# A spectral weight prepared with its transforms folded by symmetry, and the work on W1 placed behind it

**Profile.** The page is one execution under the profiler, slowest core; times in us unless marked ns, Lnnn a source line. Parts: engine busy times, 40 slices in busy tenths (PEclk is TensorE's granted clock), DMA queues, the critical chain, the costliest instruction groups (busy, mean ns, idle before and its releaser), DMA issues.

```text
span 2025.0 us, 34587 instructions
## 1 busy us (share of the span) xinstructions
PE 1889.9 (93%) x12395; PEld 1188.5 (59%) x12416; DVE 1378.3 (68%) x2394; ACT 917.4 (45%) x1523; POOL 971.3 (48%) x678
## 2 busy tenths in 40 slices
PE   7887888599849999999999999999999999999999
PEld 6443344376636657575665757566575756657574
DVE  3789999778967565666666566666656666665663
ACT  3577778665644434243343424334342533424250
POOL 0687778555336435253543425354343635434361
PEclk9999999799979999999999999999999999999999
DMA  7153337379991432323142232314233232323221
GB/s 260 63 188 125 125 109 261 100 213 288 282 284 42 79 80 75 66 64 70 53 79 74 70 78 63 70 53 79 67 75 80 63 64 58 79 61 75 65 43 42
DMA packets 283004, 210.63 MB, mean 104 GB/s; under 512 B 193106, under 2 KB 227538, under 8 KB 281043
## 3 DMA queue, kind: packets, MB, share of 16 engines
q1 hardware_dynamic: 282836, 208.35, 38.0%
HBM read 103.97 MB, written 66.56 MB: 84 GB/s over the span
## 4 chain that ended last, share of the span: by engine, by line
PE 77%; DVE 10%; issue 4%; ACT 3%; DMA 2%; POOL 2%; SPq 1%; DVEq 0%; ACTq 0%; POOLq 0%
PE psum L1974 33%; PE psum L1930 29%; PE psum L1837 9%; PE psum L1888 2%; DVE bn L1248 2%; PE psum L1800 1%; PE psum L1879 1%; DVE arena L1405 1%; DVE ring L1455 1%; PE psum L1897 1%; DVE va L1241 1%; POOL arena L693 1%; DMA taps<-taps_copies 1%; DVE bn L1413 1%; ACT ring L967 1%
## 5 line engine op out<-in xcount | busy, mean ns | idle before, releaser
L1974 PE MATMUL psum<-arena 128*128 128x512 f16 x3072 | 668.3, 379 | 0.0
L1930 PE MATMUL psum<-arena 128*128 128x256 f16 x5376 | 598.1, 273 | 29.1 <-DMA arena<-taps 23.4
L1930 PEld LDWEIGHTS psum<-arena 128*128 128x128 f16 x5376 | 524.9, 98 | 105.6 <-issue 31.2
L1974 PEld LDWEIGHTS psum<-arena 128*128 128x128 f16 x3072 | 300.6, 98 | 355.6
L1837 PE MATMUL psum<-m_parts,taps 128*128 128x512 f16 x1536 | 359.0, 390 | 47.2 <-DVE taps L1377 44.2
L826 POOL TENSOR_SCALAR arena<-ring,sc 128x512 f16<-128x512 f32 x192 | 298.4, 1566 | 136.2 <-ACT ring L1091 131.1
L1837 PEld LDWEIGHTS psum<-m_parts,taps 128*128 128x128 f16 x1536 | 151.2, 100 | 228.0 <-issue 68.1
L673 POOL TENSOR_TENSOR va<-va,mhalf 128x4 f32<-128x4 f32 x47 | 48.2, 1026 | 468.7 <-DVE va L1241 468.3
L1105 ACT ACTIVATE ring<-psum 128x256 f32<-128x256 f32 x96 | 36.9, 384 | 358.3 <-PE psum L1930 347.7
L826 POOL TENSOR_SCALAR arena<-spare,sc 128x512 f16<-128x512 f32 x64 | 99.4, 1565 | 182.3 <-ACT spare L1091 180.4
L1675 DVE SCALAR_TENSOR_TENSOR arena<-ring,sc,arena 128x512 f16<-128x512 f32 x192 | 178.5, 930 | 11.8 <-POOL arena L826 11.8
(11 more groups left out here) (202 smaller groups left out, 2440.1 us busy)
## 6 DMA issues: line engine op xcount, KB each, us to landing
arena<-in_x SPq DMA_DIRECT2D x16, 1024.0 KB, 7.5
x_scratch<-arena SPq DMA_DIRECT2D x16, 1024.0 KB, 5.3
taps<-taps_copies SPq DMA_DIRECT2D x64, 256.0 KB, 4.2
y_scratch<-arena SPq DMA_DIRECT2D x32, 512.0 KB, 6.1
arena<-y_scratch SPq DMA_DIRECT2D x15, 1024.0 KB, 6.1
arena<-x_scratch SPq DMA_DIRECT2D x15, 1024.0 KB, 5.5
out<-arena SPq DMA_DIRECT2D x15, 1024.0 KB, 4.3
taps<-taps_copies SPq DMA_DIRECT2D x64, 128.0 KB, 4.5
```

What stands on the lines that cost most here:

```text
L1930: last = pe.matmul(chain(p), w1_sb[i][:, a, k, p * P:(p + 1) * P], gt[:, 4 * i + 2 * b + k, :], start=start and n == 0, stop=stop and n == ...
L1974: last = pe.matmul(bank(4 + j % 2), hid[:, a, hc, j * P:(j + 1) * P], w2_sb[:, b, hc, :], start=(p == 0 and not lower and n == 0), stop=(p ...
```

**Timings so far.**

| what | value |
| --- | --- |
| time, median of 3 runs | 2027.48 us (2026.27 to 2029.81) |
| the profiled execution: time, span | 2026.81 us, 2025.0 us |
| busy: TensorE, VectorE, GpSimd, ScalarE | 1889.9, 1378.3, 971.3, 917.4 us |
| mean granted clock of TensorE | 0.976 |
| TensorE busy, 0 to 40 us and 40 to 80 us | 31.38 us, 30.52 us |
| GpSimd busy, 70 to 80 us and 90 to 110 us | 1.13 us, 19.84 us |

**Computes.**

```python
def _L0_ffn_ref(x, w_freq_real, w_freq_imag, bias):
    w = jax.lax.complex(w_freq_real, w_freq_imag)        # 512 x 512
    x_freq = jnp.fft.fft(x, axis=-1)
    y_freq = jnp.einsum('bnd,do->bno', x_freq, w)
    y = jnp.real(jnp.fft.ifft(y_freq, axis=-1))
    return y + bias
...
x = L0_attn_x                                            # 4 x 2048 x 512
x = x + 0.5 * _L0_ffn_ref(_layernorm(x), w_real, w_imag, bias)
x = x + _L0_attn_ref(_layernorm(x), ...)                 # s4d, then gelu(g @ fc1_w.T + fc1_b) @ fc2_w.T + fc2_b
x = x + 0.5 * _L0_ffn_ref(_layernorm(x), w_real, w_imag, bias)
```

**Change tried.** The input rows 256 to 511 of `wr` and `wi` are turned about by a mirror matrix on TensorE (three products each), VectorE forms sums and differences of the two halves and folds their columns, and the first transform then runs over 256 rows and 256 columns with one extra row (`edge_re`, `edge_im`, `middle_cos`) and 20 products; the second has 20 products too. Only half of the tables is loaded. On VectorE the split of the bias moves ahead of the matrix, and the statistics of the first group, the splits of the taps and all splits of W1 go behind M's peaks; on ScalarE the sums over W1 and its scaling go behind or between the even halves of M; on GpSimd the first group's power moves ahead of the mix of W1, and the reduction of M's peak ahead of that of W1's. The products of the taps go behind the second transform.

```diff
-            for i, (dst, src) in enumerate(((wr_sb, wr), (cos_sb, cos_t), (wi_sb, wi), (sin_sb, sin_t))):
-                sp.dma_start(dst, src.rearrange("(k p) n -> p k n", p=P)).then_inc(table_loaded[i // 2], 16)
+
+            sp.dma_start(wr_sb, wr.rearrange("(k p) n -> p k n", p=P)).then_inc(table_loaded[0], 16)
+            for dst, src in ((cos_sb[:, 0:2, :], cos_t), (sin_sb, sin_t)):
+                sp.dma_start(dst, src[0:HALF_C, :].rearrange("(k p) n -> p k n", p=P)).then_inc(trig_or_copies, 16)
+            sp.dma_start(middle_cos, cos_t[HALF_C:HALF, :]).then_inc(trig_or_copies, 16)
+            sp.dma_start(wi_sb, wi.rearrange("(k p) n -> p k n", p=P)).then_inc(table_loaded[1], 16)
...
-            reduce_peaks(0)
-            reduce_peaks(1)
-            x_power(0, 0)
-            w1_mix(0)
-            reduce_peaks(2)
+            pool.memset(mirror, 0.0).then_inc(pool_set, 1)
+            pool.wait_ge(pool_set, 13)
+            pool.affine_select(out=mirror, in_=mirror, compare_op=ALU.not_equal, fill=1.0, base=-P, pattern=[[1, P]],
+                               channel_multiplier=1).then_inc(pool_set, 1)
+            pool.wait_ge(table_loaded[0], 16)
+            pool.tensor_tensor(edge_re[:, low_rest], middle_real[:, low_rest], middle_real[:, down], ALU.add).then_inc(pool_set, 1)
+            pool.wait_ge(table_loaded[1], 16)
+            pool.tensor_tensor(edge_im[:, low_rest], middle_imag[:, low_rest], middle_imag[:, down], ALU.subtract).then_inc(pool_set, 1)
 
             pool.memset(bias_rows, 0.0).then_inc(bias_ones, 1)
             pool.wait_ge(bias_ones, 1)
             for i in range(3):
                 pool.memset(bias_rows[32 * i:32 * i + 1, :], 1.0).then_inc(bias_ones, 1)
             pool.wait_ge(bias_ones, 4)
+            reduce_peaks(0)
+            reduce_peaks(1)
+            x_power(0, 0)
+            reduce_peaks(2)
+            w1_mix(0)
...
+            def column(dst, src, sign):
+                act.activation(dst[..., 0:1], src, ACT.Copy, scale=sign).then_inc(prep_a, 1)
+
+            act.wait_ge(prep_v, V["real_sum"])
+            column(re_real, real_sum[:, :, 0:1], 1.0)
+            column(im_imag, real_sum[:, :, HALF_C:HALF], -1.0)
+            column(edge_re, middle_real[:, 0:1], 1.0)
+            column(edge_im, middle_real[:, HALF_C:HALF], -1.0)
+            act.wait_ge(prep_v, V["imag_dif"])
+            column(re_imag, imag_dif[:, :, 0:1], 1.0)
+            column(im_real, imag_dif[:, :, HALF_C:HALF], 1.0)
...
-            a_first(0)
+            def column(dst, src, sign):
+                act.activation(dst[..., 0:1], src, ACT.Copy, scale=sign).then_inc(prep_a, 1)
+
+            act.wait_ge(prep_v, V["real_sum"])
+            column(re_real, real_sum[:, :, 0:1], 1.0)
+            column(im_imag, real_sum[:, :, HALF_C:HALF], -1.0)
+            column(edge_re, middle_real[:, 0:1], 1.0)
+            column(edge_im, middle_real[:, HALF_C:HALF], -1.0)
+            act.wait_ge(prep_v, V["imag_dif"])
+            column(re_imag, imag_dif[:, :, 0:1], 1.0)
+            column(im_real, imag_dif[:, :, HALF_C:HALF], 1.0)
             act.wait_ge(prep_v, V["nx"])
             act.activation(tmp_b, tmp_a, ACT.Exp).then_inc(prep_a, 1)
             act.wait_ge(prep_a, A["exp"])
             act.activation(tmp_b, tmp_b, ACT.Ln, bias=1.0).then_inc(prep_a, 1)
+            a_first(0)
...
-            w1_sum(0)
-            w1_sum(1)
-            a_first(2)
-            w1_sum(2)
-            w1_sum(3)
-            a_first(3)
...
-            act.wait_ge(prep_v, V["scales1"])
+            m_even(0)
+            m_even(1)
+            m_even(2)
+            w1_sum(0)
+            m_even(3)
+            w1_sum(1)
+            w1_sum(2)
+            w1_sum(3)
+            act.wait_ge(prep_v, V["scales2"])
             act.wait_ge(prep_a, A["sum3"])
             w1_scale(0, range(4))
-            m_even(0)
             w1_high(A11)
-            m_even(1)
             w1_high(A12)
-            m_even(2)
             w1_high(A22)
             w1_mixed_high(0, 0, S1)
-            m_even(3)
+            act.wait_ge(prep_pe, E["taps"])
...
+            def fold(dst, src, first, op, name):
+                for k in range(2):
+                    dve.wait_ge(mirrored, 1 + first + k)
+                    ins = dve.tensor_tensor(dst[:, k, :], src[:, k, :], bank(4 + first + k), op)
+                done(ins, name)
+
+            dve.wait_ge(table_loaded[0], 16)
+            fold(real_sum, wr_sb, 0, ALU.add, "real_sum")
+            fold(real_dif, wr_sb, 0, ALU.subtract, "real_dif")
+            own("real_sum")
+            done(dve.tensor_tensor(re_real[:, :, low_rest], real_sum[:, :, low_rest], real_sum[:, :, down], ALU.add),
+                 "re_real")
+            own("real_dif")
+            done(dve.tensor_tensor(im_real[:, :, low_rest], real_dif[:, :, low_rest], real_dif[:, :, down],
+                                   ALU.subtract), "im_real")
+            dve.wait_ge(table_loaded[1], 16)
+            fold(imag_dif, wi_sb, 2, ALU.subtract, "imag_dif")
+            fold(imag_sum, wi_sb, 2, ALU.add, "imag_sum")
+            own("imag_dif")
+            done(dve.tensor_tensor(re_imag[:, :, low_rest], imag_dif[:, :, low_rest], imag_dif[:, :, down], ALU.add),
+                 "re_imag")
+            own("imag_sum")
+            done(dve.tensor_tensor(im_imag[:, :, low_rest], imag_sum[:, :, low_rest], imag_sum[:, :, down],
+                                   ALU.subtract), "im_imag")
             dve.wait_ge(smalls_loaded, 16 * N_SMALLS)
             done(dve.scalar_tensor_tensor(out=tmp_a, in0=logs, scalar=-1.0, in1=logs, op0=ALU.mult, op1=ALU.min),
                  "nx")
+            done(dve.tensor_scalar(half_bias[:, :], half_bias[:, :], 0.5, None, ALU.mult), "half")
+            bias_steps = [0]
+
+            def split_bias(at, n):
+                for _ in range(n):
+                    if at.start:
+                        dve.wait_ge(bias_parted, bias_steps[0])
+                        dve.tensor_tensor(bias_rest[at, :], bias_rest[at, :], bias_parts[at, :], ALU.subtract)\
+                           .then_inc(bias_parted, 1)
+                        bias_steps[0] += 1
+                    dve.wait_ge(bias_parted, bias_steps[0])
+                    dve.tensor_copy(bias_parts[at, :], bias_rest[at, :]).then_inc(bias_parted, 1)
+                    bias_steps[0] += 1
+
+            own("half")
+            dve.tensor_copy(bias_rest, half_bias[:, :]).then_inc(bias_parted, 1)
+            bias_steps[0] += 1
+            split_bias(slice(0, P), 1)
...
+            a_transposed(1)
+            split_bias(slice(32, 64), 1)
+            split_bias(slice(64, P), 2)
...
+            m_whole(0)
+            m_whole(1)
             dve.wait_ge(peaks_reduced, 1)
...
+            m_whole(2)
+            m_whole(3)
+            x_stats(Tile(0, 0, 0, 0, 0), range(GT))
+            aggregate(0, x_bn, x_aggr, 0)
+            x_variance(0)
+            dve.wait_ge(peaks_reduced, 2)
+            done(dve.tensor_reduce(bounds[:, 2:3], peak_all[:, 5:9], AX_X, ALU.max), "bound1")
+            own("bound1")
+            exponents(1, bounds[:, 2:3], 1)
+            dve.tensor_scalar(scale(S_M), bounds[:, 4:5], 2.0 ** 14, None, ALU.mult)
+            dve.tensor_scalar(scale(C_B), bounds[:, 4:5], 2.0 ** 14 * 2 * C, None, ALU.mult)
+            done(dve.tensor_scalar(scale(C_M), bounds[:, 0:1], 2.0 ** -14 * 0.5 / C, None, ALU.mult), "scales1")
+            x_shift(0, 0)
+
+            dve.wait_ge(prep_a, A["sum3"])
+            done(dve.tensor_tensor(peak_k[:, :], peak_k[:, :], colsb[:, HC:HC + KC], ALU.mult), "pkw")
+            own("pkw")
+            done(peak_of(4, peak_k[:, :]), "peaks2")
+            own("scales1")
+            m_flat = m_parts[:, :, :, :].rearrange("p s k n -> p s (k n)")
+            m_src = m_full.rearrange("p k n -> p (k n)")
+            done(dve.tensor_scalar(m_flat[:, 0, :], m_src, scale(S_M), None, ALU.mult), "mhigh")
+            dve.wait_ge(peaks_reduced, 3)
+            exponents(1, peak_all[:, 4:5], 2)
+            dve.tensor_scalar(scale(C_W1), bounds[:, 0:1], 2.0 ** -12, None, ALU.mult)
+            done(dve.tensor_scalar(n2ws[:, :], colsb[:, HC:HC + KC], bounds[:, 4:5], 2.0 ** 12, ALU.mult, ALU.mult),
+                 "scales2")
...
             done(dve.tensor_scalar(mix_s[:, :], mix_s[:, :], scale(C_MIX), None, ALU.mult), "mixw")
-            dve.wait_ge(prep_a, A["sum3"])
-            done(dve.tensor_tensor(peak_k[:, :], peak_k[:, :], colsb[:, HC:HC + KC], ALU.mult), "pkw")
-            own("pkw")
-            done(peak_of(4, peak_k[:, :]), "peaks1")
-            a_transposed(3)
-            dve.wait_ge(peaks_reduced, 2)
-            exponents(1, peak_all[:, 4:5], 1)
-            dve.tensor_scalar(scale(C_W1), bounds[:, 0:1], 2.0 ** -12, None, ALU.mult)
-            done(dve.tensor_scalar(n2ws[:, :], colsb[:, HC:HC + KC], bounds[:, 4:5], 2.0 ** 12, ALU.mult, ALU.mult),
```

(173 more changed lines are left out.)

35 lines of the change are left out of this document (6 added, 29 removed).

**Estimate beforehand.** The prediction took GpSimd's W1 work in the preparation to set the end: first group's power near 98 us, 12 us earlier than 110.66, everything later shifted by it at unchanged pace, giving 2015.5 us, range 2007 to 2024.

**Effect.** The edit cost 1.4% of the run time.

The changed kernel took 2059.12 us (median of six runs, 2050.99 to 2060.96) where the kernel before took 2028.55 us on the same chip (six runs, 2026.27 to 2029.94). The ratio is 1.0142, with a 95% interval of 1.0119 to 1.0164: slower by about 30 us, where about 12 us less was forecast. The profiled execution took 2059.24 us with a span of 2057.4 us, 32.4 us longer than the span before.

The account below looks back on a forecast made before the run.

Parts of the forecast that it names:

- After it the kernel runs at a pace the diff leaves alone: Whole kernel after the preparation: pace unchanged, so only how much earlier the first groups get going counts.
- The transforms get shorter by some 20 us of TensorE: Transforms in the preparation on TensorE: about 25 us removed, about 5 put back by the mirror products.
- Matrix ready at 55 to 58 us, first product at about 66: Preparation: matrix's last split at 55 to 58 us; first matrix product, behind W1 splits, about 66 instead of 80.09 us.
- Scaling at 50 to 55 us, with GpSimd's one blank perhaps returning elsewhere: W1 scaling in the preparation: start 50 to 55 us; GpSimd saves some 15 us at most, less if blank returns.
- First group's power near 98 us: GpSimd, end of the preparation: first group's power near 98 us, 12 us earlier, and the rest shifted by it.
- The strongest way to end slower: Preparation: VectorE's queue serialises, scaling slips to 65 us, blank returns; power about 116 us, time 2033 us; slower 0.05.
- the rival: The prediction's slower case in the preparation: late scaling and returning blank, time 2033 us; slower given 0.05.

**Why the prediction was wrong.**

Main cause: the change takes 198 instructions out of TensorE's stream, and that puts the loop of the last phase at a place where each return costs 5.85 us more. With 16 instructions that do nothing put ahead of that loop, the changed kernel fell from 2059.12 to 2035.19 us. With 58 of them put into the kernel before, and nothing else, that kernel rose from 2028.39 to 2054.58 us and its loop turn from 178.36 to 184.10 us; the changed kernel's is 184.21. The smaller part is the preparation: with the 16 instructions in place, putting GpSimd's three all-reduces in one row took off another 6.4 us (2028.75), and leaving out VectorE's low parts of W1 13.2 more (2015.51). Together these three close the gap between the measured time and the forecast, the last of them at the price of work left out.

What a return costs is read from the windows of the kernel after at one return (stretch and length, busy time and count of PE, PEld, DVE, ACT, POOL, then granted clock, DMA share, GB/s):

```profile
1129.00:1131.00 2.00, 0.32 (x2) 0.10 (x1) 1.70 (x6) 0.00 (x0) 0.00 (x0) 1.00 0.00 0
1131.00:1134.00 3.00, 0.57 (x4) 0.42 (x4) 0.29 (x3) 0.00 (x0) 1.02 (x1) 0.71 0.02 8
1134.00:1138.00 4.00, 4.00 (x21) 2.82 (x20) 1.31 (x3) 0.77 (x2) 0.00 (x0) 0.50 0.02 6
1138.00:1142.00 4.00, 4.00 (x34) 3.38 (x33) 1.31 (x3) 1.95 (x5) 0.00 (x0) 0.87 0.00 0
```

and of the kernel before at the same return:

```profile
1119.50:1121.50 2.00, 1.09 (x7) 0.36 (x5) 1.00 (x2) 0.00 (x0) 0.00 (x0) 1.00 0.00 1
1121.50:1124.50 3.00, 3.00 (x29) 2.54 (x28) 0.99 (x6) 0.77 (x2) 1.02 (x1) 1.00 0.03 8
1124.50:1128.50 4.00, 4.00 (x38) 3.41 (x36) 2.77 (x7) 2.91 (x6) 0.00 (x0) 1.00 0.02 6
1128.50:1132.50 4.00, 4.00 (x39) 3.57 (x38) 2.60 (x6) 3.22 (x7) 3.70 (x3) 1.00 0.34 66
```

After the change the second product of a turn starts 4.39 us after the last one of the turn before (1129.07 to 1133.46); before it was 1.0 us (0.91 of waiting and a product). That is 3.4 us. Then the clock, which hadn't fallen at the kernel before's one short wait, stands at 0.50, the lower of its two levels (1.2 GHz), after TensorE had been busy for 0.9 of 5 us: in the 8 us from 1134 on it makes 55 products where 8 us at full clock hold 77. The missing 22, at 0.104 us each, are 2.3 us. Together 5.7, of the 5.85 measured. While TensorE waits the second time, one packet of the instruction queue is on the DMA engines; the DMA view of the kernel after between 1130.9 and 1133.3 us:

```profile
q8 instruction: 1, 0.02, 2.3%
```

In the kernel before, such a packet follows the return too, between 1121.2 and 1123.5 us, but TensorE works all the while:

```profile
q8 instruction: 1, 0.02, 3.1%
```

On such a return, the page "Runtime: NRT & Kernel Launch" of the Trainium skill says, in "Instruction fetch mechanics", that a taken branch whose target isn't in the current two-page window must have the target page fetched first. The trace agrees, with a wait of 0.8 to 2.7 us at every return of every kernel here, and shows a second one, of 2.4 to 3.0 us, in the two kernels whose loop stands at the costly place. That this place lies just ahead of a block's end is worked out from the counts of instructions; no trace shows it by itself.

Step by step:

- **"After it the kernel runs at a pace the diff leaves alone": this step failed, and it decided the sign.** It was true of the work and false of the code's place: five returns gave 29.2 us of the 32.4.
- **The transforms get shorter by some 20 us of TensorE (25 removed, 5 put back by the mirror products): right in kind, mis-sized.** The products took 18.6 us, with about 6 for their extra rows and 8 for the mirrors, instead of 46.5: 22 removed, 8 put back, 14 gained. M's last peak was formed at 42.1 us instead of 74.0, as other work had moved behind it too.
- **Matrix ready at 55 to 58 us, first product at about 66: wrong.** The matrix was ready at 63.0 and the first product came at 79.62 us, 0.5 us earlier than before. Two things held it. VectorE waited 4.48 and 4.72 us for what GpSimd did between its blanks, ahead of the matrix; with the three all-reduces in one row the matrix was ready at 55.9 us. And between the matrix and the product, where the prediction left 8 to 11 us, VectorE makes six W1 splits in 15.7 us, in the order of its queue. Before the change they lay ahead of the matrix, from 57.6 us on, among the steps that put M together. With zero fills in their place as well, the product came at 67.16 us.
- **Scaling at 50 to 55 us, with GpSimd's one blank perhaps returning elsewhere: mis-sized.** It came at 57.91 us. Moving the power between two all-reduces made three blanks of 6.96, 5.97 and 7.82 us, 20.8 us in sum, of which some 12 lie behind the inputs that GpSimd also waited for. With the all-reduces in one row (and the 16 instructions) one blank of 7.07 us was left and the time fell by 6.4 us, to 2028.75 us, that of the kernel before.
- **First group's power near 98 us: mis-sized.** It came at 108.30 us, 2.4 us earlier than before instead of 12, and by the second group the changed kernel was 1.4 us behind: TensorE's next twelve products took 4.44 us instead of 2.75, with the clock below full between 110 and 120 us (0.83).
- **The strongest way to end slower, 2033 us by a scaling that slips to 65 us, a returning blank and a first power at about 116 us:** the blanks came, but the scaling slipped only to 57.91 us, and the power was earlier than before (108.30 against 110.66 us), not later. The changed kernel with the 16 instructions took 2035.19 us, near that figure, but in part by chance: its power was at 112.05 us, and only 3.2 us of its 8.8 us of longer span stood at the start of the last phase; the rest is in the loop. So the rival isn't what made 2059.

What stays open: even at its better place the changed kernel's loop takes 179.65 us a turn, 1.3 more than before the change, most of it in the single waits (1.65 to 2.24 against 0.82 to 1.20 us); which place in a block is best wasn't tried. What GpSimd does in its blanks isn't shown. And two of six runs of the changed kernel took 2051 us, four 2059 to 2061, for a reason that no trace here tells.

**What to carry to other kernels.**

When a change adds or removes instructions ahead of a long loop, look at the loop's returns in the chain of waits before and after: here a second wait behind one single product came from the loop's place in the instruction stream, and a few idle instructions ahead of the loop tested that in one run. Try ordinary GpSimd work before or behind a row of partition all-reduces instead of between them; here that order was worth 6.4 us. And work that is moved "behind" something on an in-order queue stands in front of all that follows: M's last peak came 32 us earlier and the first product 0.5, since 15.7 us of splits, which had stood among the steps that form M, now stood ahead of it.

**What the runs showed of the hardware that was not expected.**

- Sixteen TensorE instructions that do nothing were worth 24 us of 2059, and 58 of them cost 26 us of 2028, by the place that they gave the loop behind them.
- A wait of 2.43 us behind a wait of 1.68, with one product between, sent the granted clock to 0.50 for several us; single waits of 0.91 and 1.65 us at the same return left it at 1.00. A single wait of 2.24 us, at another return of the kernel with the 16 instructions, was followed by 0.61 over 4 us, so it doesn't take a second wait.
- GpSimd sat blank 5.97 to 7.82 us between a partition all-reduce and a tensor operation, in either order. Memsets are no such operation: in the kernel before, one began at 74.44 us right behind an all-reduce of 74.17, and the blank came behind the memsets. An all-reduce behind another waited 4.17 us, and that wait ended with VectorE's peak.
- VectorE's split and GpSimd's mix slow each other: a mix took 3.2 us beside the splits and 2.35 us with none, and a split 3.3 us beside GpSimd's work and 1.24 us where GpSimd stood idle (two splits from 70.18 us on in the kernel before, 2.47 us). The page "SBUF — State Buffer" of the Trainium skill, section "SBUF: two separate sides", names one port pair that these two engines share, with an exclusive lock; the trace agrees that both get slower, and no run here shows a lock.
